# Two expert stages of a hybrid stack: every expert on every token, or tokens sorted by expert in DRAM

### What is the reference?

```python
def _ffn(x, w1, b1, w2, b2):
    h = jax.nn.gelu(x @ w1.T + b1)
    return h @ w2.T + b2

# D_MODEL = 128, D_FF = 512, N_EXPERTS = 8, TOP_K = 2; x is normalised first
x = x + mamba(layernorm(x))
x = x + ffn(layernorm(x))      # shared expert + the two best of 8 experts, weighted by the softmax of their logits
x = x + attention_b(layernorm(x))
x = x + ffn(layernorm(x))      # the same weights again
x = x + attention_a(layernorm(x))
x = ternary_ffn(x)
x = gated_recurrence(x)
x = ternary_ffn(x)
```

### Which lines change?

`ffn_phase` gives way to `moe_phase`. Tokens are taken in two halves of 2048. For a half the kernel normalises and routes, counts by matmul where each token's two copies go when they are sorted by expert and every expert's part is filled up to tiles of 512 rows (15 tiles a half), scatters the normalised rows to DRAM by indirect DMA on GpSimd, and then runs 15 passes, each on one tile: SyncE reads the tile's expert into a register and loads that expert's split weights (1 MB), its biases and the tile's 256 KB of rows; TensorE turns the rows to channels and, after the pass, the output back to rows, which go to DRAM. GpSimd gathers each token's two output rows, VectorE weighs and adds them, TensorE turns them back, and they are added to X. The shared expert's 8 passes stand four ahead of the 30 tiles and four behind. The first call also splits the weights and stores them to DRAM, and the mamba phase fills the DRAM of the rows with zeros. Apart from that, in mamba a few operations of the input and output norms change place in the order of ScalarE, VectorE and GpSimd, and in `attna` the first two loads of the scores stage are issued by SyncE within the projection stage, ahead of the stores of the third and fourth batch.

The diff, cut to its core (of the expert phase the new lines alone):

```diff
--- before.py
+++ after.py
...
+HALF_TOK = TOK // 2
+TILES = 2 * HALF_TOK // CH + N_EXP - 1
+HALF_CH = NCH // 2
+GROUPS = HALF_TOK // P
+
+
+def moe_phase(nc, name, X, K, w, xs_dram, ys_dram, split_dram, first):
...
+    RING = 3
+    NT2 = 2 * TILES
+    UNITS = NT2 + NCH
+    HEAD = HALF_CH
+    R = 15
...
+        MIX_AT = [HEAD + TILES + 4 + 3 * q for q in range(HALF_CH)] + [UNITS + q for q in range(HALF_CH)]
...
+            if first:
+                for e in range(N_FFN):
+                    if e >= 2:
+                        sp.wait_ge(s["w_hi"], e - 1)
+                        sp.wait_ge(s["w_lo"], e - 1)
+                    for i, m in enumerate(("ffn_w1", "ffn_w2")):
+                        sp.dma_start(raw[e % 2][:, i * FF:(i + 1) * FF], w[m][:, e * FF:(e + 1) * FF]).then_inc(raw_loaded[e % 2], 16)
+                    if e >= 3:
+                        sp.dma_start(split_dram[e - 2, :, :, :], Wt[(e - 2) % RING][:].bitcast(F32)).then_inc(split_stored[(e - 2) % RING], 16)
+                sp.wait_ge(s["w_hi"], N_FFN)
+                sp.wait_ge(s["w_lo"], N_FFN)
+                sp.dma_start(split_dram[0, :, :, :], Wsh[:].bitcast(F32)).then_inc(s["shared_loaded"], 16)
+                for e in (N_FFN - 2, N_FFN - 1):
+                    sp.dma_start(split_dram[e, :, :, :], Wt[e % RING][:].bitcast(F32)).then_inc(split_stored[e % RING], 16)
+                for i in range(RING):
+                    sp.wait_ge(split_stored[i], 16 * len([e for e in range(1, N_FFN) if e % RING == i]))
...
+            def load(n):
+                a, j = n // TILES, n % TILES
+                if j == 0:
+                    sp.wait_ge(s["owners"], a + 1)
+                if n >= RING:
+                    sp.wait_ge(s["down"], n - RING + HEAD + 1)
+                    sp.wait_ge(s["y_kept"], n - RING + 1)
+                e = sp.value_load(owner_i[a][0:1, j:j + 1], min_val=0, max_val=N_EXP - 1)
+                sp.dma_start(Wt[n % RING][:].bitcast(F32), split_dram[bass.ds(e + 1, 1), :, :, :].rearrange("o p a c -> (o p) a c")).then_inc(w_loaded[n % RING], 16)
+                sp.dma_start(bt[n % RING][:], w["moe_bias_e"][bass.ds(e + 1, 1), :, :].rearrange("o p c -> (o p) c")).then_inc(w_loaded[n % RING], 16)
+                if j == 0:
+                    sp.wait_ge(scattered[a], 2 * GROUPS * 16)
+                if n >= RING:
+                    sp.wait_ge(s["tx_in"], n - RING + 1)
+                sp.dma_start(rows[n % RING][:], xs_dram[a][j * CH:(j + 1) * CH, :].rearrange("(u p) d -> p u d", p=P)).then_inc(rows_loaded[n % RING], 16)
+
+            def store(n):
+                a, j = n // TILES, n % TILES
+                sp.wait_ge(s["yt"], n + 1)
+                sp.dma_start(ys_dram[a][j * CH:(j + 1) * CH, :].rearrange("(u p) d -> p u d", p=P), yt[n % 2][:]).then_inc(stored[a][n % 2], 16)
+
+            for n in range(NT2):
+                load(n)
+                if n >= RING + 1:
+                    store(n - RING - 1)
+            for n in range(NT2 - RING - 1, NT2):
+                store(n)
+            for a in range(2):
+                for i in range(2):
+                    sp.wait_ge(stored[a][i], 16 * len([n for n in range(a * TILES, (a + 1) * TILES) if n % 2 == i]))
 
...
+            def rows_to_channels(n):
+                pe.wait_ge(rows_loaded[n % RING], 16 * (n // RING + 1))
+                if n == 0:
+                    pe.wait_ge(s["route"], 2 * R)
+                after(pe, s["tx_hi"], n)
+                after(pe, s["tx_lo"], n)
+                for u in range(SUB):
+                    m = pe.transpose(bank_p[0][:, u * P:(u + 1) * P], rows[n % RING][:, u, :], K["ident"][:])
+                m.then_inc(s["tx_in"], 1)
...
+                    n = tile_of(g)
+                    W, hi, lo = Wt[n % RING], tx_hi[n % 2], tx_lo[n % 2]
+                    pe.wait_ge(w_loaded[n % RING], 32 * (n // RING + 1))
+                    pe.wait_ge(s["tx_hi"], n + 1)
+                    pe.wait_ge(s["tx_lo"], n + 1)
+                for f in range(NF):
+                    after(pe, s["gelu_hi"], (g - 1) * NF + f + 1)
+                    cols = slice(f * P, (f + 1) * P)
+                    split_matmul(pe, bank_h[f][:], W[:, 0, cols], W[:, 1, cols], hi[:], lo[:], True, True).then_inc(s["up"], 1)
...
+            def outputs_to_rows(n):
+                pe.wait_ge(s["y_kept"], n + 1)
+                after(pe, s["yt"], n)
+                if n == 0:
+                    pe.wait_ge(s["lg"], NCH)
+                after(pe, s["mixed_added"], len([c for c in range(NCH) if MIX_AT[c] < n + HEAD + 1]))
+                for u in range(SUB):
+                    m = pe.transpose(bank_p[1][:, u * P:(u + 1) * P], y[n % 2][:, u * P:(u + 1) * P], K["ident"][:])
+                m.then_inc(s["y_back"], 1)
...
+            up(0)
+            ranks(0)
...
+            for c in (6, 7):
+                logits(c - 2)
+                to_tokens(c)
+            up(3)
+            down(2)
+            for c in (6, 7):
+                from_tokens(c)
+            down(3)
+            for c in (6, 7):
+                logits(c)
+            ranks(1)
+            for n in range(2):
+                rows_to_channels(n)
+            up(HEAD)
+            for g in range(HEAD, UNITS):
+                n = tile_of(g)
+                if g + 1 < UNITS:
+                    up(g + 1)
+                if n + 2 < NT2:
+                    rows_to_channels(n + 2)
+                if 1 <= n <= NT2:
+                    outputs_to_rows(n - 1)
+                for c in range(NCH):
+                    if MIX_AT[c] == g:
+                        mixed_to_channels(c)
+                down(g)
...
+            def gelus(g):
+                b = bias[:, 0, :] if shared_of(g) is not None else bt[tile_of(g) % RING][:]
+                if first and g == 0:
+                    act.wait_ge(s["w_lo"], N_FFN)
+                if g == 0:
+                    act.wait_ge(s["smalls"], 16 * len(SMALLS))
+                if shared_of(g) is None:
+                    n = tile_of(g)
+                    act.wait_ge(w_loaded[n % RING], 32 * (n // RING + 1))
                 for f in range(NF):
+                    act.wait_ge(s["up"], g * NF + f + 1)
                     if f == 0:
+                        after(act, s["down"], g - 1)
+                    after(act, s["gelu_lo"], (g - 1) * NF + f + 1)
+                    act.activation(h[:, f, :], bank_h[f][:], ACT.Gelu_apprx_tanh, bias=b[:, f:f + 1])
+                    act.activation(h_hi[g % 2][:, f, :], bank_h[f][:], ACT.Gelu_apprx_tanh, bias=b[:, f:f + 1]).then_inc(s["gelu_hi"], 1)
+
+            def high(n):
+                act.wait_ge(s["tx_in"], n + 1)
+                if n >= 2:
+                    act.wait_ge(s["up"], (n - 2 + HEAD + 1) * NF)
+                act.activation(tx_hi[n % 2][:], bank_p[0][:], ACT.Copy).then_inc(s["tx_hi"], 1)
+
+            def keep_y(n):
+                act.wait_ge(s["down"], n + HEAD + 1)
+                after(act, s["y_back"], n - 1)
+                act.activation(y[n % 2][:], bank_y[(n + HEAD) % 2][:], ACT.Identity, bias=bt[n % RING][:, NF:NF + 1]).then_inc(s["y_kept"], 1)
...
+            if first:
+                split(0)
+            for c in (0, 1):
+                normalise(c)
+            for c in (0, 1):
+                keep(c)
+            for c in (2, 3):
+                normalise(c)
+            for c in (2, 3):
+                keep(c)
+            if first:
+                for e in range(1, N_FFN):
+                    split(e)
+            gate(0)
+            gelus(0)
+            gelus(1)
+            for c in (4, 5):
+                normalise(c)
+            gelus(2)
+            for c in (4, 5):
+                keep(c)
+            gelus(3)
+            for c in (6, 7):
+                normalise(c)
+            for c in (6, 7):
+                keep(c)
+            gate(1)
+            for n in range(2):
+                high(n)
+            gelus(HEAD)
+            for g in range(HEAD, UNITS):
+                n = tile_of(g)
+                if g + 1 < UNITS:
+                    gelus(g + 1)
+                if n + 2 < NT2:
+                    high(n + 2)
+                if n < NT2:
+                    keep_y(n)
...
+            def scatter(a, u):
+                if u == 0:
+                    pool.wait_ge(s["slots"], a + 1)
+                if u % SUB == 0:
+                    pool.wait_ge(s["xt"], a * HALF_CH + u // SUB + 1)
+                for k in range(2):
+                    pool.indirect_dma_start(xs_dram[a], bass.IndirectOffsetOnAxis(slot_i[a][:, k, u:u + 1], 0), xt[a][:, u, :], None).then_inc(scattered[a], 16)
+
+            def gather(c):
+                a, i = c // HALF_CH, c % HALF_CH
+                if i == 0:
+                    for q in range(2):
+                        pool.wait_ge(stored[a][q], 16 * len([n for n in range(a * TILES, (a + 1) * TILES) if n % 2 == q]))
+                after(pool, s["mixed"], c - 1)
```

(267 more changed lines are left out.)

499 lines of the change are left out of this document (228 added, 271 removed).

### What does the profiler show before the change?

One profiled execution on the slowest core, in us unless ns is written; L12 is line 12 of the kernel. 1 busy time (PEld: TensorE's weight loads), 2 busy tenths in 40 slices (PEclk: granted clock), 3 DMA queues, 4 the chain that ended last, 5 costly groups with the idle time before them and its releaser, 6 DMA issues. The chain is left out here.

```text
span 3460.8 us, 49237 instructions
## 1 busy us (share of the span) xinstructions
PE 2943.1 (85%) x13620; PEld 1775.1 (51%) x13620; DVE 1990.2 (58%) x3853; ACT 2110.4 (61%) x3472; POOL 951.0 (27%) x1032
## 2 busy tenths in 40 slices
PE   6777876999997948999996799998739999977887
PEld 3555564788882524545542478886312222224445
DVE  2565565766663547777764766665842322336566
ACT  4545553888883105666664588886329999964334
POOL 2454453444441101122121244443210000003214
PEclk8999998999995769999998799999769999988897
DMA  1000001000003331212212100000111111111000
GB/s 56 1 1 1 0 1 56 7 1 1 0 0 88 96 88 27 66 42 58 57 41 58 62 1 1 0 0 17 48 63 41 42 41 41 43 48 29 8 6 25
DMA packets 50491, 109.32 MB, mean 32 GB/s; under 512 B 9417, under 2 KB 12362, under 8 KB 49946
## 3 DMA queue, kind: packets, MB, share of 16 engines
q1 hardware_dynamic: 50330, 107.55, 11.2%
HBM read 69.97 MB, written 33.82 MB: 30 GB/s over the span
## 5 line engine op out<-in xcount | busy, mean ns | idle before, releaser
L2040 ACT ACTIVATE attnas_PT<-attnas_ST 128x1024 f32<-128x1024 f32 x512 | 471.3, 1136 | 40.6 <-PE attnas_ST L1987 40.6
L1575 ACT ACTIVATE attnbs_PT<-attnbs_bank_b 128x512 f32<-128x512 f32 (+3 forms) x768 | 331.5, 498 | 190.3 <-PE attnbs_bank_b L1495 183.4
L1485 PE MATMUL attnbs_bank_a<-attnb_KA,attnb_QA 120*128 120x512 f32 (+3 forms) x768 | 278.3, 397 | 55.5 <-DVEq L1621 38.2
L1593 DVE CUSTOM_DVE_ANT_0 attnbs_masked<-attnbs_bank_a,attnbs_mask 128x384 f32<-128x384 f32 (+3 forms) x512 | 232.1, 488 | 115.6 <-PE attnbs_bank_a L1485 96.4
L1998 PE MATMUL attnas_O<-attnas_PT,attnas_VA 128*32 128x512 f32 x2048 | 274.3, 608 | 8.8 <-DVE attnas_sums L2054 7.8
L1495 PE MATMUL attnbs_bank_b<-attnb_QA,attnb_KA 122*128 122x512 f32 (+3 forms) x768 | 267.0, 385 | 16.7 <-DMA attnb_QA<-attnbs_nmT 16.0
L1987 PE MATMUL attnas_ST<-attnas_QA,attnas_KA 32*128 32x512 f32 x1024 | 213.8, 499 | 46.3 <-DMA attnas_KA<-attna_k 44.6
L1987 PEld LDWEIGHTS attnas_ST<-attnas_QA,attnas_KA 32*128 32x128 f32 x1024 | 89.0, 183 | 305.8 <-ACT attnas_PT L2040 243.3
L396 ACT ACTIVATE moe_a_h<-moe_a_bank_h,moe_a_b 128x512 f32<-128x512 f32 x292 | 210.3, 720 | 37.7 <-PE moe_a_bank_h L139 37.5
L1655 POOL TENSOR_SCALAR_AFFINE_SELECT attnbs_PT<-attnbs_PT 128x256 f32<-128x256 f32 x256 | 103.7, 409 | 470.7 <-ACT attnbs_PT L1575 466.5
L396 ACT ACTIVATE moe_b_h<-moe_b_bank_h,moe_b_b 128x512 f32<-128x512 f32 x292 | 210.7, 722 | 35.4 <-PE moe_b_bank_h L139 35.0
(11 more groups left out here) (444 smaller groups left out, 6919.7 us busy)
## 6 DMA issues: line engine op xcount, KB each, us to landing
attnb_QA<-attnb_rel SPq DMA_DIRECT2D x16, 768.0 KB
attnas_QA<-attna_q SPq DMA_DIRECT2D x128, 64.0 KB
attnb_rel<-attnbr_rows SPq DMA_DIRECT2D x16, 384.0 KB, 3.0
attnb_QA<-attnb_q SPq DMA_DIRECT2D x96, 64.0 KB
attnb_KA<-attnb_k SPq DMA_DIRECT2D x96, 64.0 KB
moe_a_raw<-in_ffn_w SPq DMA_DIRECT2D x18, 256.0 KB, 3.3
moe_b_raw<-in_ffn_w SPq DMA_DIRECT2D x18, 256.0 KB, 3.1
attnb_o<-attnbs_sums SPq DMA_DIRECT2D x68, 64.0 KB
```

The source lines that it names most:

```text
L1485: pe.matmul(bank[:, 0:m1 - m0], QA[p][0:ROWS_A, g, nt * P:(nt + 1) * P], KA[p][0:ROWS_A, g, m0:m1], start=True, stop=True).then_inc(s["til ...
L1575: act.activation(PT[q % PT_RING][:, g, 0:width], bank_b[u % RING_B][:, 0:width], ACT.Exp).then_inc(s["exp"], 1)
L1593: dve.tensor_tensor_reduce(masked[at % RING_A][:, 0:width], bank_a[at % RING_A][:, 0:width], mask[:, CH - width:], 1.0, -3e38, ALU.add, AL ...
L2040: act.activation(PT[u % RING][:, 2 * pr:2 * pr + 2, :], ST[bank_of[u, pr]][:], ACT.Exp).then_inc(s["exp"], 1)
```

### How long did it take before?

| | |
|---|---|
| time, median of three | 3459.6 us |
| profiled execution | 3462.49 us, span 3460.8 us |
| granted TensorE clock, mean | 0.906 |
| busy over the span: TensorE, VectorE, ScalarE, GpSimd | 85%, 58%, 61%, 27% |
| first and last gelu of moe_a | 588.9 and 1045.8 us |
| first and last gelu of moe_b | 1943.6 and 2400.6 us |
| one gelu of 128x512 in moe_a, ScalarE | 720 ns mean, x292, done twice per block (L396 and L397) |

### Faster or slower?

The kernel now needs 5.4% more time.

The changed kernel takes 3648.31 us (median of four runs, 3644.43 to 3652.76) against 3462.65 us before on the same chip: a ratio of 1.0536, 95% interval 1.0517 to 1.0555, slower by 186 us. The profiled execution has a span of 3642.6 us at a mean granted clock of 0.83 (before 3460.8 us at 0.906).

What follows compares the result with a forecast made beforehand. The loop through late-requested rows was to bound the tiles at 13.5 us each. Expert stages +147 us (1125 against 978), attention loads -18 and mamba reordering -6 led to 3580 us, range 3310 to 3730.

Steps and rivals of the forecast that it cites:

- the expert stages: Both expert stages together: 1125 us against 978 before the change, so +147 us.
- the loop through the rows' load: Expert tiles: rows requested only once the output three tiles earlier is kept, wanted before the next down projection; 13.5 us a tile.
- The size of the loop: Each expert tile: 8 us issues, weights and rows, 1 transposes, 2.7 down projection, 0.7 copy; 12.4 us, 13.5 with clock falling.
- The two TensorE terms: Within each tile's round: 1 us of transposes and 2.7 us of down projection.
- The weights' landing: Each tile's 1 MB weight load: priced at 6.4 us to land, within 8 us for issues, weights and rows.
- The queue: Each tile's rows load stands behind 1 MB of weights in the same queue; 8 us for issues, weights and rows.
- What stands around the tiles: Norm, routing and scatters ahead of the tiles: 130 us first stage, 95 second; gathers behind: 45 us each.
- The attention loads: Attention a: loads now precede the scores stage, whose first matmul had come after its first load; -18 us.
- The mamba order: Mamba stage: reordering the operations of the input and output norms; -6 us.

### Why was the prediction right on the direction, and which terms were off?

The prediction was 3580 us in a range of 3310 to 3730; 3648 us came out, slower as forecast and inside the range. The mechanism it named holds; two large terms were mis-sized in opposite directions: the expert stages lost 95 us more than forecast, and mamba gained 62 us more. So part of the closeness is luck: without the unforeseen gain in mamba the kernel would have taken about 3710 us (an estimate, 3648 + 62), still inside the range but near its end.

- **The main cause: the loop through the rows' load.** The prediction said that a tile's rows are asked for only when the output three tiles earlier is kept, behind 1 MB of weights in the same queue, while TensorE wants them before its next down projection, so that every tile waits out a DMA. The trace shows that round at 13.6 us, and TensorE waiting 138.7 us for rows in moe_a and 137.1 in moe_b. With the rows asked for one tile earlier, into a fourth buffer, and nothing else changed, the kernel took 3321.8 us instead of 3648.3; the tile pace fell from 13.96 to 8.37 us. 60 tiles at 5.59 us less are 335 us, 327 were measured: the late load turns a change that is 4% faster without it into one 5% slower. (Half of those 4% is the new order in mamba, below.)
- **The size of the loop: right as a sum, mixed by term.** Predicted 13.5 us a tile, measured 13.96 and 14.02. From kept output to rows in: 8 us predicted, 7.0 measured (808.19 to 815.15). Transposes of rows and outputs 1.6 us against 1, down projection 4.4 against 2.7, copy 0.7. The two TensorE terms had been put at the higher clock level, with 1.1 us added for the lower one; the fall cost 2.1 us, as the same work takes 3.8 us in the kernel with the rows ahead, at a granted clock of 0.94 over the tiles, and 6.0 here, at 0.76.
- **The weights' landing: too high.** The megabyte was priced with another load of that size, 6.4 us; it lands in 5.0. The Trainium skill, page "DMA: Bandwidth & Descriptors", section "Bandwidth", gives 6.15 us for 1 MB issued from GpSimd, counted as the span in which the DMA engines are busy. Here SyncE issued it and it landed 5.0 us after its issue, so the measurement decides.
- **The queue: as predicted.** The prediction had the rows queued behind 1 MB of weights. Put ahead of the weights after the same waits, without a fourth buffer, the rows landed in 3.0 us instead of 5.3 and the kernel took 3369.0 us, 279 us less than as changed. The Trainium skill, page "DMA: Bandwidth & Descriptors", section "Two DMAs through the same engine are not ordered", has the descriptors (the pieces of a transfer) of one queue of a DMA engine starting in order; by that rule the rows' pieces start behind those of the weights, and the two landing times agree. The kernel with the rows asked for a tile earlier adds that an early request alone is enough: its rows took 5.6 us to land, and TensorE did not wait for them.
- **What stands around the tiles: too low.** Predicted 130 us ahead of the tiles in the first stage and 95 in the second, and 45 behind. Measured 148 (498.2 to 646.6) and 110 (2005.9 to 2115.7), and 59 behind both. No row had priced an indirect DMA; one occupies GpSimd for 0.95 to 1.01 us with 0.30 us between two, so 32 scatters or gathers take some 40 us. With the tiles at 834 us (646.6 to 1062.6 and 2115.7 to 2534.0) against 810, the expert stages took 1210 us, not 1125. The prediction had also put them at 978 us in the kernel before, where the trace has 969. So they lost 241.6 us, not 147.
- **The attention loads: wrong in part.** The step that failed is that the loads move off the path at no cost, -18 us. The scores stage, with what follows it, did get 16.6 us shorter, but the projection stage grew by 11.3 us: -5.3 us in all. SyncE now spends 16 us there issuing each of the two sets of loads, ahead of the projection's stores; that this is why the stage grew is likely, but no run takes these loads back alone.
- **The mamba order: mis-sized by a factor of ten.** It was put at -6 us; the stage became 68 us shorter, and with that order alone in the kernel before, the time went from 3465.1 to 3394.7 us. Before, ScalarE's next input norm waited seven times, 43.2 us in all, for an offset that VectorE computed only after the state update. With the order changed that wait is gone. It is not the whole 68 us: TensorE's busy time in the stage also fell by 19 us, at a granted clock of 0.95 instead of 0.92 with the order alone, and how the 68 us divide is not shown.
- **Open.** The attention stage b, whose code did not change, is 14 us longer (884 us), and it is about as long in the two kernels that only move the rows' load (885 and 882), against 871 in the kernel before and 866 in that kernel with the new order in mamba. Of the 14 us, 12 lie in the stretch of its scores (588 us before, 600 after). No run tells why.

By the same traces, cutting the passes from 73 to 38 pays little even with the rows ahead: moe_a is then 459.5 us long (498.6 to 958.1) against 485, moe_b 426 against 484: 83 us for both. A tile costs 8.4 us, where a pass took 6.4: TensorE is busy 6.9 us of it (200.74/29) with eight transposes more, and its up projections still wait for weights and biases (22.3 us in moe_a) and for the low part of the rows from VectorE (17.6 us). And some 170 to 210 us of a stage, with only the eight shared passes in them, go to norm, routing, scatter and gather.

### What carries over to other kernels?

Follow a buffer from the moment it is free to the moment its next content is wanted, on the engine that wants it first in program order: if that distance is shorter than the load, the load's latency is paid in every round, however idle all engines look. Loads of a different need should not share one wait: the small load that is wanted first goes ahead of the large one, or gets its own, deeper ring. And a loop that waits can be paid twice: over the tiles TensorE's granted clock was 0.76 with the wait and 0.94 without it, and the matmuls took longer at the lower one.

### What did the runs show of the hardware?

- 256 KB of rows landed in 5.3 us behind 1 MB in the same queue and in 3.0 us ahead of it.
- An indirect DMA of 128 rows of 512 bytes holds GpSimd for 0.94 to 0.96 us (median), and a gather lands 2.6 us (median) after its issue. The Trainium skill, page "Perfetto Trace Analysis", section "DMA Instruction — SWDGE (GPSIMD)", says that the profile ends such an instruction when its last descriptor has been written, not when the data has landed; the trace agrees.
- Over the 30 tiles of moe_a the granted clock was 0.76 where TensorE waited for the rows of nearly every tile (busy 249.65 of 404.7 us) and 0.94 where they were asked for a tile earlier (200.74 of 242.7 us); the same 937 matmuls took 49 us more busy time at 0.76.
- SyncE needed 0.8 us from the kept output to the issue of the load whose address it reads from SBUF.
